# First message stage: node rows gathered by an accumulating transfer onto the sorted edge rows; path registers loaded an iteration ahead

### Which function is being tuned?

```python
def _gine_layer(x, edge_attr, src, dst, eps_l, W1_l, b1_l, W2_l, b2_l, n_nodes):
    msg = jax.nn.relu(x[src] + edge_attr)                       # message stage 1
    agg = jax.ops.segment_sum(msg, dst, num_segments=n_nodes)
    h = (1.0 + eps_l) * x + agg
    h = jax.nn.relu(h @ W1_l.T + b1_l)
    return h @ W2_l.T + b2_l
def _L2_gnn_ref(x, src, dst):
    msg_sum = jax.ops.segment_sum(x[src], dst, num_segments=n)  # message stage 2
    deg = jax.ops.segment_sum(jnp.ones_like(dst, dtype=x.dtype), dst, num_segments=n)
    return msg_sum / jnp.maximum(deg, 1.0)[:, None]
def _L3_gnn_ref(src_feats, cj, ci, src_idx, dst_idx):
    weighted = src_feats * cj
    agg = jax.ops.segment_sum(weighted[src_idx], dst_idx, num_segments=N_NODES)  # message stage 3
    return agg * ci

x = _layernorm(x + _L0_gnn_ref(x, edge_index, edge_attr_2, ...), axis=-1)
x = _layernorm(x + _L1_gnn_ref(x, edge_attr_32, ..., edge_index), axis=-1)
x = _layernorm(x + _L2_gnn_ref(x, src, dst), axis=-1)
x = _layernorm(x + _L3_gnn_ref(x, node_vec1, node_vec1_n2, src, dst), axis=-1)
```

### What was edited?

In message stage 1 the sorted edge rows are loaded into eight buffers, in place of four. GpSimd gathers a node row with a transfer that adds it to the attributes in that buffer, and its own addition is gone. ScalarE applies the relu from the buffer. Its part that prepares the row numbers now comes first among the three operations of that part. SyncE reloads a buffer when the group eight before has gone to `sent`.

In all three message stages VectorE's twelve path registers are kept across iterations: four are loaded after the sixth step, and at the end of an iteration two are moved and four are loaded. The wait for `sent` is made twice in an iteration, before the first and the fifth step, each for the tile of the last step of its four.

```diff
@@ SyncE
-            def load_by_dst(i, m):
+            def load_by_dst(i, s, m):
+                r, g = 4 * s + m, 8 * i + 4 * s + m
                 if not (isinstance(i, int) and i == 0):
-                    sp.wait_ge(with_attr, 4 * (i - 1) + m + 1)
-                n = len(quad_tiles(i, m))
-                sp.dma_start(edge_rows[m][:, 0:n, :].rearrange("p t w -> p (t w)"),
+                    sp.wait_ge(sent_at, g - 7)
+                n = G - UNUSED if octet_last(i, s, m) else G
+                sp.dma_start(edge_rows[r][:, 0:n, :].rearrange("p t w -> p (t w)"),
...
-            quads(sp, load_by_dst)
+            eights(sp, load_by_dst)
@@ GpSimd
-                def add_attr(i, m):
-                    n = len(quad_tiles(i, m))
-                    pool.wait_ge(x_at[m], quad_moved(0, i + 1, m))
-                    nc.gpsimd.tensor_tensor(xg[m][:, 0:n, :], xg[m][:, 0:n, :], edge_rows[m][:, 0:n, 0:D],
-                                            ALU.add).then_inc(with_attr, 1)
...
+                def get_onto(i, s, m):
+                    r, n = 4 * s + m, G - UNUSED if octet_last(i, s, m) else G
+                    pool.wait_ge(from_at, 8 * i + r + 1)
+                    pool.sem_inc(pool_turns, 1)
+                    for t in range(n):
+                        nc.gpsimd.indirect_dma_start(edge_rows[r][:, t, 0:D], None, xt[1],
+                                                     bass.IndirectOffsetOnAxis(at_four[r][:, t:t + 1], 0),
+                                                     bounds_check=bound[NT - 1], oob_is_err=True,
+                                                     compute_op=ALU.add).then_inc(x_at[m], 16)
@@ ScalarE
+                def stage_sorted(i, s, m):
...
+                    act.wait_ge(by_dst_in[r], 16 * (i + 1))
+                    nc.scalar.activation(at_four[r][:, 0:n], edge_rows[r][:, 0:n, D], ACT.Relu).then_inc(from_at, 1)
+                    nc.scalar.activation(src_row[:, cs], edge_rows[r][:, 0:n, D], ACT.Relu)
+                    copy(keys[:, cs, 1:3], edge_rows[r][:, 0:n, D + 1:RW])
+
+                def body_sorted(i, s, m):
...
+                    act.wait_ge(x_at[m], quad_moved(0, 2 * i + s + 1, m))
+                    nc.scalar.activation(sent[:, ds(g * G, n), 0:D], edge_rows[r][:, 0:n, 0:D],
+                                         ACT.Relu).then_inc(sent_at, 1)
+                    if not (isinstance(i, int) and g + 4 >= NG):
+                        stage_sorted(i + s, 1 - s, m)
@@ VectorE
-                def steps_from(at, n):
-                    return nc.values_load_multi_w_load_instructions(
-                        sched[:, ds(at, n)], engines=(mybir.EngineType.DVE,), min_val=0, max_val=PACK * BLOCKS - 1,
-                        skip_runtime_bounds_check_because="the path holds tile + 512 block by construction")[1]
+                path = [nc.vector.alloc_register(f"path_{l}_{n}") for n in range(STEP_UNROLL + 4)]
+
+                def load_path(at, first):
+                    nc.vector.reg_load(path[first:first + 4], sched[:, ds(at, 4)])
...
+                def sent_for(n):
+                    dve.wait_ge(sent_at, (l - 1) * NG + 1 + (tile_of(value(n)) >> 2))
+
+                for first in (0, 4, 8):
+                    load_path(first, first)
                 with dve.Fori(0, NSTEPS // STEP_UNROLL) as i:
-                    values = steps_from(i * STEP_UNROLL, STEP_UNROLL + 4)
-                    dve.wait_ge(sent_at, (l - 1) * NG + 1 + (tile_of(values[-1]) >> 2))
                     for j in range(STEP_UNROLL):
-                        spread_tile(values[4 + j], j % 4)
-                        add_step(values[2 + j], (j + 2) % 4, i * STEP_UNROLL + j)
-                values = steps_from(NSTEPS, 4)
+                        if j % 4 == 0:
+                            sent_for(7 + j)
+                        spread_tile(value(4 + j), j % 4)
+                        add_step(value(2 + j), (j + 2) % 4, i * STEP_UNROLL + j)
+                        if j == 5:
+                            load_path(i * STEP_UNROLL + 12, 4)
+                    for n in (2, 3):
+                        nc.vector.reg_mov(path[n], value(n + 8))
+                    load_path(i * STEP_UNROLL + 16, 8)
                 for j in range(2):
-                    add_step(values[2 + j], (j + 2) % 4, NSTEPS + j)
+                    add_step(value(2 + j), (j + 2) % 4, NSTEPS + j)
```

More of the change, by code:

```diff
@@ L1 @@
 from contextlib import ExitStack
-from itertools import zip_longest
+from itertools import product, zip_longest
 import concourse.bass as bass
@@ L169, in gnn_program @@
         ci = hat[1][:, :, :].rearrange("p t k -> p (t k)")[:, 0:COLS]
-        sched = hat[1][:, :, :].rearrange("p t k -> p (t k)")[0:1, XC:XC + NSTEPS + 8].bitcast(I32)
+        sched = hat[1][:, :, :].rearrange("p t k -> p (t k)")[0:1, XC:XC + NSTEPS + 16].bitcast(I32)
         col_no = attr2[:, :, :].rearrange("p t a -> p (t a)")
-        assert 2 * XC <= TILES * K and XC + NSTEPS + 8 <= TILES * K and XC <= 2 * TILES
+        assert 2 * XC <= TILES * K and XC + NSTEPS + 16 <= TILES * K and XC <= 2 * TILES
         xg = [sb(f"xg{k}", [P, G, D]) for k in range(4)]
@@ L237, in gnn_program @@
         picked = [cut([P]) for _ in range(4)]
-        rank_path = cut([NSTEPS + 8], ARENA - 4 * STEP * D + TILES)
+        rank_path = cut([NSTEPS + 16], ARENA - 4 * STEP * D + TILES)
         scratch = sb("scratch", [P, B, D])
@@ L277, in gnn_program @@
                                            for name in ("rows_in", "row_keys_at", "rows_sent"))
-        by_dst_in = [sem(f"by_dst_in_{m}") for m in range(4)]
+        by_dst_in = [sem(f"by_dst_in_{m}") for m in range(8)]
         from_at, x_at = sem("from_at"), [sem(f"x_at_{m}") for m in range(4)]
-        with_attr, sent_at = sem("with_attr"), sem("sent_at")
+        sent_at = sem("sent_at")
         spread_at, step_out, step_added = sem("spread_at"), sem("step_out"), sem("step_added")
@@ L400, in quads, with eights @@
                     body(i, m)
+        def eights(eng, body):
+            for s, m in product(range(2), range(4)):
+                body(0, s, m)
+            with eng.Fori(1, NG // 8 - 1) as i:
+                for s, m in product(range(2), range(4)):
+                    body(i, s, m)
+            for s, m in product(range(2), range(4)):
+                body(NG // 8 - 1, s, m)
+            for m in range(NG % 8):
+                body(NG // 8, 0, m)
         def octets(eng, body, chunks_too=False):
@@ L611, in _ @@
             load_mlp()
-            def load_by_dst(i, m):
+            def load_by_dst(i, s, m):
+                r, g = 4 * s + m, 8 * i + 4 * s + m
                 if not (isinstance(i, int) and i == 0):
-                    sp.wait_ge(with_attr, 4 * (i - 1) + m + 1)
-                n = len(quad_tiles(i, m))
-                sp.dma_start(edge_rows[m][:, 0:n, :].rearrange("p t w -> p (t w)"),
-                             by_dst.rearrange("(p t) w -> p (t w)", p=P)[:, ds((4 * i + m) * (G * RW), n * RW)]
-                             ).then_inc(by_dst_in[m], 16)
+                    sp.wait_ge(sent_at, g - 7)
+                n = G - UNUSED if octet_last(i, s, m) else G
+                sp.dma_start(edge_rows[r][:, 0:n, :].rearrange("p t w -> p (t w)"),
+                             by_dst.rearrange("(p t) w -> p (t w)", p=P)[:, ds(g * (G * RW), n * RW)]
+                             ).then_inc(by_dst_in[r], 16)
             def load_nodes(l):
@@ L822, in get @@
                                                      bounds_check=bound[NT - 1], oob_is_err=True).then_inc(x_at[m], 16)
-                def add_attr(i, m):
-                    n = len(quad_tiles(i, m))
-                    pool.wait_ge(x_at[m], quad_moved(0, i + 1, m))
-                    nc.gpsimd.tensor_tensor(xg[m][:, 0:n, :], xg[m][:, 0:n, :], edge_rows[m][:, 0:n, 0:D],
-                                            ALU.add).then_inc(with_attr, 1)
[L830 to L834, removed]
+                def get_onto(i, s, m):
[7 more added lines that the diff above has]
+                                                     compute_op=ALU.add).then_inc(x_at[m], 16)
                 after_nodes(pool, l - 1)
-                get(0, 0)
-                get(0, 1)
-                quads(pool, body)
                 if l == 1:
-                    add_attr(QUADS, 0)
-                    add_attr(QUADS, 1)
+                    eights(pool, get_onto)
+                else:
+                    quads(pool, get)
             def nodes(l):
@@ L1110, in stage @@
                 def stage(i, m):
[L1111 to L1119, removed]
+                    copy(at_four[m][:, :], src_row[:, ds((4 * i + m) * G, G)]).then_inc(from_at, 1)
                 def body(i, m):
@@ L1124, in body @@
                     act.wait_ge(x_at[m], quad_moved(l - 1, i + 1, m))
[L1125 to L1130, removed]
+                    copy(sent[:, ds(g * G, n), 0:D], xg[m][:, 0:n, :]).then_inc(sent_at, 1)
```

(37 more changed lines are left out.)

### Where does the old version spend its time?

The page is one execution under the profiler, slowest core; times in us unless marked ns, Lnnn a source line. Parts: engine busy times, 40 slices in busy tenths (PEclk is TensorE's granted clock), DMA queues, the critical chain, the costliest instruction groups (busy, mean ns, idle before and its releaser), DMA issues.

```text
span 4493.6 us, 58468 instructions
## 1 busy us (share of the span) xinstructions
PE 2784.5 (62%) x9670; PEld 1580.5 (35%) x9670; DVE 3616.3 (80%) x10237; ACT 974.5 (22%) x2517; POOL 3259.5 (73%) x2936
## 2 busy tenths in 40 slices
PE   5577777777777760000037777785777775777776
PEld 4455455454545440000013333453333332333332
DVE  7599898999999888663048888797888887888888
ACT  2233333333332322231001111263000022000002
POOL 7777777777777777787778888267777744777770
PEclk9655555555555555555567778897788887888878
DMA  8400000000000004432111111142000023000025
GB/s 271 121 14 13 12 12 13 13 13 13 12 13 13 13 13 150 133 112 67 26 22 24 24 24 24 28 133 79 12 12 12 12 93 144 12 12 12 12 63 171
DMA packets 194920, 221.21 MB, mean 49 GB/s; under 512 B 111661, under 2 KB 169916, under 8 KB 194874
## 3 DMA queue, kind: packets, MB, share of 16 engines
q1 hardware_dynamic: 55706, 167.50, 11.1%
q0 software_dynamic: 87584, 46.82, 6.7%
q10 hardware_dynamic: 51584, 6.41, 0.9%
HBM read 114.29 MB, written 106.23 MB: 49 GB/s over the span
## 4 chain that ended last, share of the span: by engine, by line
POOL 30%; issue 17%; DVE 7%; DMA 4%; PE 2%; ACT 1%; DVEq 1%; POOLq 0%; SPq 0%; ACTq 0%
POOL xg L820 19%; POOL by_dst L808 10%; DMA edge_rows<-by_dst 3%; DVE small L1807 1%; DVE small L1788 1%; POOL xg L827 1%; DMA x<-arena 1%; DVE xs L1745 1%; DVE arena L1821 0%; ACT arena L995 0%; DVE small L1816 0%; ACT at_four L1117 0%; PE psum L1296 0%; PE psum L1313 0%; PE psum L1320 0%
## 5 line engine op out<-in xcount | busy, mean ns | idle before, releaser
L1296 PE MATMUL psum<-arena 128*128 128x256 f32 (+1 forms) x2928 | 1220.2, 550 | 1097.8 <-DVE arena L1916 1092.2
L820 POOL DMA_INDIRECT xg<-x,at_four x1173 | 1235.5, 1053 | 352.6 <-issue 316.4
L1296 PEld LDWEIGHTS psum<-arena 128*128 128x128 f32 x2928 | 576.4, 246 | 1743.7 <-DVE arena L1916 1742.7
L1914 DVE TENSOR_SCALAR arena<-row_no,keys 128x128 f32<-128x128 f32 x1464 | 414.3, 283 | 456.2 <-ACT arena L1128 235.9
L1916 DVE SCALAR_TENSOR_TENSOR arena<-attr,keys,arena 128x256 f32 (+1 forms) x1464 | 711.8, 486 | 3.4
L1927 DVE TENSOR_TENSOR xs<-xs,psum 128x256 f32 x1470 | 604.8, 411 | 1.7 <-DVE xs L1927 1.1
L808 POOL DMA_INDIRECT by_dst<-edge_rows,at_four x391 | 445.2, 1139 | 131.9 <-issue 118.9
L763 POOL DMA_INDIRECT xg<-in_x_dram,at_four x303 | 314.9, 1039 | 112.2 <-issue 90.5
L1220 PE MATMUL psum<-w_b,arena 32*128 32x160 f32 x784 | 341.2, 535 | 0.0
L1218 PE MATMUL psum<-w_a,arena 128*128 128x160 f32 x784 | 327.5, 520 | 1.2 <-ACT arena L934 1.2
L948 ACT ACTIVATE arena<-arena,one 128x512 bf16<-128x512 bf16 x392 | 250.7, 710 | 139.2 <-DVE arena L1541 139.2
(11 more groups left out here) (218 smaller groups left out, 4738.7 us busy)
## 6 DMA issues: line engine op xcount, KB each, us to landing
x<-arena SPq DMA_DIRECT2D x48, 768.0 KB, 5.9
xg<-x,at_four POOLq DMA_INDIRECT x1173
state_even<-arena SPq DMA_DIRECT2D x16, 840.0 KB, 5.4
state_odd<-arena SPq DMA_DIRECT2D x16, 840.0 KB, 7.1
arena<-state_even SPq DMA_DIRECT2D x16, 840.0 KB, 4.5
arena<-state_odd SPq DMA_DIRECT2D x16, 840.0 KB, 7.1
arena<-x SPq DMA_DIRECT2D x16, 768.0 KB, 5.2
x_plain<-arena SPq DMA_DIRECT2D x16, 768.0 KB, 3.2
```

The costliest lines, as they stand in the source:

```text
L820: nc.gpsimd.indirect_dma_start(xg[m][:, t, :], None, xt[l], bass.IndirectOffsetOnAxis(at_four[m][:, t:t + 1], 0), bounds_check=bound[NT - ...
L1296: nc.tensor.matmul(bank(b, HB * w), picked[b], spread_flat[b][:, 0:HB * w], start=True, stop=True).then_inc(step_out, 1)
L1914: v.tensor_scalar(picked[b], row_no[:, :], keys[:, ds(t, 1), 1], None, ALU.is_equal)
```

### What were the times without the change?

| | |
|---|---|
| time, median of 3 runs | 4498.82 us (4497.62 to 4499.94) |
| profiled execution, its time | 4495.83 us |
| profiled execution, span | 4493.6 us |
| VectorE busy | 3616.3 us (80%) |
| GpSimd busy | 3259.5 us (73%) |
| TensorE busy, matmuls | 2784.5 us (62%) |
| ScalarE busy | 974.5 us (22%) |

### Faster or slower?

Slower: a run takes 2.7% more time than it did.

| | before | after |
|---|---|---|
| time, median | 4499.38 us (4497.62 to 4499.94) | 4622.14 us (4620.74 to 4622.90) |
| ratio, 95% interval | | 1.0273 (1.0255 to 1.0291) |
| profiled span | 4493.6 us | 4620.7 us |
| message stage 1, first gather to last sum | 2282.5 to 2894.4: 611.9 us | 2287.7 to 3042.9: 755.2 us |
| message stage 2 | 548.1 us | 539.8 us |

The kernel is 2.7% slower. Message stage 1 lost 143.3 us. Stages 2 and 3 gave back 20.7 us.

What follows compares the result with a forecast made beforehand. Message stage 1 was taken as bound by VectorE, with GpSimd the next limit. From 4498.8 us the prediction took 60 us for stage 1 and 6 us for stages 2 and 3, giving 4434 us, between 4400 and 4500.

Steps and rivals of the forecast that it cites:

- the price of an adding gather: Message stage 1, GpSimd: an adding gather costs what a plain one does; 98 groups take 534 us, not 566.
- this lag: End of message stage 1: VectorE can end some 10 us after GpSimd's last gather, which goes out near 2803 us.
- the register loads: Message stage 1, VectorE: without 1.17 us idle at each iteration's head, steps take 517 us, 71 us less.
- a quarter off the stage's gain: Message stage 1: 80 us cut to 60 us for loads still visible and engines waiting for each other.
- Stages 2 and 3: VectorE follows the gathers and its gaps hide there; these stages together give 6 us.
- The finer wait: Message stages 2 and 3: waiting more finely for gathered rows saves about 3 us at each end.
- strongest way to slower: Message stage 1: adding gathers issue in 1.55 us, not 1.035; stage ends near 3020, time about 4620 us; slower 0.12.

### Why was the prediction wrong?

The forecast was 4434 us, between 4400 and 4500; measured were 4622.14 us.

**The step that failed: the price of an adding gather.** The prediction let the adding gather cost GpSimd what the plain one costs, on no row, since the kernel before had no adding transfer. Over 500 us of message stage 1 (2330 to 2830 us) an adding gather held GpSimd for 1596 ns on average, a plain one in the kernel before for 1035. With 391 gathers that is 219 us more. The removed additions, 98 of 0.55 us, give back 54 us, and the gaps between the gathers grew by some 14 us (80.4 us for 264, before 92.8 us for 346). The sum is 179 us, and GpSimd's stretch from the first gather to the end of the last one did grow from 563.3 to 742.7 us. The main cause of the slower kernel is thus that the adding moved from GpSimd's arithmetic (0.55 us for a group of four tiles) into the issue of its transfers (0.56 us for every tile). It is shown by the changed kernel with a plain gather in the same place, everything else left alone: it took 4455.61 us, 166.5 us less, some 8 us of that from a quicker chip, and its gathers 534.8 us from first to last. With the new gather alone and VectorE's loop as before the kernel took 4646.58 us, so the loop has no share in the loss.

**Why 143 and not 179 us.** Before, VectorE bounded the stage and ended 48.6 us after GpSimd. Now GpSimd bounds it, and VectorE ends 12.4 us after its last gather, so 36 us of the loss were paid from VectorE's lag. The prediction had this lag right in kind: it forecast some 10 us after the last gather. It put the last gather of before at 2835 us, though: there the chain of waits passes from GpSimd to VectorE, and by the line of the gather the last one starts at 2844.8.

**What the issue goes by.** Halving the width of the adding gather left it at 1563 ns. Halving its rows brought it to 1417. A plain gather of 128 rows makes 32 packets and an adding one 143. At half the width it still made 144, at half the rows 79. So more packets and a longer issue go together; that the packets cause it is argued. Rows alone do not account for the length: on a straight line through the two lengths 1270 ns would remain at no rows (an estimate: 1564 - 2 x 147), more than the whole plain gather of 128 rows takes (1010 ns). What the rest goes by, no run here shows. A queue that fills up is not needed for it: the first adding gather, after 4.39 us of idle time, took 1.65 us.

The Trainium skill, "DMA: Bandwidth & Descriptors", section "SWDGE vs HWDGE vs iDMA", says that a transfer that accumulates can be issued from GpSimd only, and that for transfers issued from GpSimd a Q7 core of GpSimd computes the descriptors in software. The trace fits this: the adding gathers are on the software queue, and GpSimd is held for 1.555 us at least by each. No run here tried another engine.

**The second step that failed: the register loads.** The prediction took 1.17 us of idle time at the head of each iteration of VectorE's eight-step loop for the price of loading twelve registers, and let all of it go, 588 us of steps down to 517, before it took a quarter off the stage's gain for loads that stay visible and for other waits. With the adding taken away VectorE bounded the stage again, and its loop took 587.5 us, against 588.4 before. The gap at the iteration's head shrank only to 0.78 us, the load moved behind the sixth step opened a new gap of 0.20 us, and the steps after a gap are 0.1 us longer. In the kernel before with the new register loop alone, stage 1 fell by 1.7 us, from 611.9 to 610.2. The chain of work shows why. Of the old gap 0.71 us were the load of twelve registers, which takes 0.85 us in all; the rest was the work for the wait and for the first step, and that stayed. The two loads of four registers last 0.34 us each. The one at the iteration's end lies under VectorE's work, but behind it the turn of the loop, hidden before, now stands open for 0.33 us, and the load in the middle is on the chain with 0.34 us. So 0.71 us went and 0.67 us came: most of the price of the loads came back in other places. This is read from the rows of one iteration of each kernel; no run left the loads out. A kernel that has the last load twice in its text took 4468.96 us, against 4466.28 with one, and says nothing of this, since the trace has 375 loads in both.

**Stages 2 and 3.** The prediction gave them 6 us, and they gave 20.7 us. The direction was right, the term too small. The register loop alone gave 10.9 and 12.2 us there, and the adding gather without it nothing (they took 547.8 and 553.1 us, before 548.1 and 552.5). The finer wait for the gathered rows shows at the end: VectorE's last addition of stage 2 starts 16.3 us after the last gather starts in the kernel before (3645.6 - 3629.3) and 12.5 us with the new loop alone (3627.2 - 3614.7). The rest is in the gathers themselves: from the first start to the last they took 531.4 us there, and 524.3 us with the new loop alone; why is not settled.

**The other side.** The prediction's strongest way to slower was named with its mechanism and its size, 1.55 us a gather and about 4620 us. The runs showed 1.60 us and 4622 us. That the totals lie so close is partly luck: message stage 1 ended at 3042.9 us and not near 3020, and the 20.7 us of stages 2 and 3 made up for most of it. What was wrong was its chance, 0.12, and a range that ended at 4500: an operation with no row in the trace had been given the price of its nearest neighbour. A slip of the sum is small beside this: 4498.8 - 60 - 6 is 4432.8, and not 4434.

### What carries over to other kernels?

A transfer that adds is not a free addition: here it cost GpSimd 0.56 us for every tile of 128 rows, where the arithmetic that it replaced cost 0.55 us for four tiles. Where an engine's issue is near the limit, time one new transfer before building on it. Idle time at the head of a loop is not the price of the loads alone that stand there (0.71 of 1.17 us here), and what is moved out of it can bring something else in: read the sequencer's own rows, and measure the period of an iteration, not the length of its gap. Before a run that adds an instruction and changes nothing is read as a price of nothing, count the instruction in its trace.

### What was not expected of the hardware?

- An adding indirect gather made about one packet for each row (143 packets for 128 rows, 79 for 64), a plain one 32 packets for 128 rows.
- Its issue took the same time for 64 and for 128 bytes a row (1563 and 1564 ns).
- A load of twelve registers took VectorE's sequencer 849 ns and one of four 343 ns (medians), and a load of four in the middle of the iteration opened a gap of 0.20 us.
